# Reciprocals of the softmax sums at the end of a step, and normalisation first in the next

## The diff under test

On VectorE the reciprocals of the sums of a head move from between the two rotations of the next-but-one step to the end of the step in which its exponentials are taken. On ScalarE the normalisation moves to the head of its step, ahead of the scan's decays and of the evictions of the values. The arithmetic stays as it was.

```diff
@@ ScalarE
                     for s in range(STEPS):
+                        if main and 2 <= s < H2 + 2:
+                            normalised(s - 2)
                         decays(s)
                         if main and s < H2:
                             if s % G2 == 0:
@@
                         if 2 <= s < H2 + 2:
-                            normalised(s - 2)
                             for kt in range(T):
                                 a = A_AT["turn", s - 2, kt]
@@ VectorE
                             rope_in(s, 0)
-                        if 2 <= s < H2 + 2:
-                            inverse_sums(s - 2)
                         if s < H2:
                             rope_in(s, 1)
@@
                         for i in units:
                             scan(i)
+                        if 1 <= s <= H2:
+                            inverse_sums(s - 1)
```

## What the kernel has to compute

```python
q = q * cos + _rotate_half(q) * sin
k = k * cos + _rotate_half(k) * sin
scores = jnp.einsum('bhqd,bhkd->bhqk', q, k) / math.sqrt(HD)
scores = jnp.where(causal[None, None], scores, jnp.finfo(jnp.float32).min)
probs = jax.nn.softmax(scores.astype(jnp.float32), axis=-1).astype(q.dtype)
out = jnp.einsum('bhqk,bhkd->bhqd', probs, v)
```

## The kernel as it stood

| | |
|---|---|
| time, median of 3 (lowest, highest) | 3114.4 us (3113.07, 3115.52) |
| profiled execution: its own time | 3116.63 us |
| profiled execution: its span | 3114.8 us |
| busy: TensorE, VectorE, ScalarE, GpSimd | 74%, 68%, 44%, 45% of the span |
| reciprocals of the sums, L1491 | 64, median 178 ns |
| normalising on ScalarE, L1044 | 256 tiles, busy 122.6 us |
| mean granted clock of TensorE | 0.848 of full speed |

### Profiler output for the unedited kernel

The page is one execution under the profiler, slowest core; times in us unless marked ns, Lnnn a source line. Parts: engine busy times, 40 slices in busy tenths (PEclk is TensorE's granted clock), DMA queues, the critical chain, the costliest instruction groups (busy, mean ns, idle before and its releaser), DMA issues. The chain is left out here.

```text
span 3114.8 us, 30492 instructions
## 1 busy us (share of the span) xinstructions
PE 2310.6 (74%) x10448; PEld 1017.7 (33%) x10448; DVE 2105.3 (68%) x2852; ACT 1373.8 (44%) x2408; POOL 1389.0 (45%) x720
## 2 busy tenths in 40 slices
PE   2455886677668678777868779778767868589979
PEld 0112223333333312334434322334434322244544
DVE  3896868878857477777775667777775758465531
ACT  4322455544445226454453326544454316345432
POOL 0464103757558401376665700276674710133321
PEclk8667797888878869889988869799987969799979
DMA  2114212323232331112212140121211150011111
GB/s 80 46 49 100 52 15 68 102 95 122 75 128 95 135 64 15 42 61 69 75 45 84 63 99 12 35 75 62 74 55 62 45 136 12 14 68 55 68 41 41
DMA packets 64461, 205.10 MB, mean 66 GB/s; under 512 B 9696, under 2 KB 25568, under 8 KB 47664
## 3 DMA queue, kind: packets, MB, share of 16 engines
q1 hardware_dynamic: 45872, 169.53, 18.0%
q10 hardware_dynamic: 18432, 33.56, 3.9%
HBM read 160.99 MB, written 37.49 MB: 64 GB/s over the span
## 5 line engine op out<-in xcount | busy, mean ns | idle before, releaser
L1196 POOL TENSOR_TENSOR region<-region 128x1024 f32<-128x1024 f32 x128 | 363.4, 2844 | 133.0 <-DMA region<-xd_d 112.0
L1479 DVE TENSOR_TENSOR_SCAN region<-region 128x1024 f32<-128x1024 f32 x128 | 386.2, 3017 | 17.6 <-POOL region L1196 17.3
L1397 DVE TENSOR_REDUCE nm<-PS 128x1 f32<-128x512 f32 x512 | 328.9, 682 | 94.0 <-PE PS L596 84.4
L349 PE MATMUL PS<-ht,pair 128*128 128x512 bf16 x768 | 307.6, 400 | 105.0 <-DVE region L1526 76.4
L964 ACT ACTIVATE region<-PS 128x1024 f32<-128x1024 f32 x256 | 250.8, 1023 | 275.1 <-PE PS L608 274.8
L350 PE MATMUL PS<-ht,pair 128*128 128x512 bf16 x768 | 307.4, 400 | 0.0
L351 PE MATMUL PS<-ht,pair 128*128 128x512 bf16 x768 | 305.0, 397 | 0.0
L1218 POOL TENSOR_TENSOR region<-region 128x512 bf16<-128x512 f32 x128 | 180.0, 1426 | 262.2 <-ACT region L1074 262.2
L1483 DVE TENSOR_TENSOR region<-region 128x1024 f32<-128x1024 f32 x128 | 265.6, 2075 | 4.4
L742 PE MATMUL PS<-identf,region 128*128 128x128 f32 x640 | 118.6, 319 | 186.4 <-ACT region L1044 160.6
L1181 POOL TENSOR_TENSOR ys<-ys,region 128x1024 f32<-128x1024 f32 x96 | 249.5, 2600 | 4.6 <-DVE region L1483 4.6
(11 more groups left out here) (198 smaller groups left out, 4890.2 us busy)
## 6 DMA issues: line engine op xcount, KB each, us to landing
pair<-pair_d SPq DMA_DIRECT2D x72, 1024.0 KB, 4.9
region<-xd_d ACTq DMA_DIRECT2D x128, 256.0 KB, 3.9
pair<-chunks SPq DMA_DIRECT2D x24, 1024.0 KB, 7.0
pair_d<-pair SPq DMA_DIRECT2D x24, 1024.0 KB, 4.8
region<-stk_d SPq DMA_DIRECT2D x96, 128.0 KB, 6.0
stk_d<-region SPq DMA_DIRECT2D x20, 384.0 KB, 7.5
xt<-x SPq DMA_DIRECT2D x4, 1024.0 KB, 6.7
region<-region SPq DMA_DIRECT2D x32, 128.0 KB, 4.0
```

The lines of the kernel that those rows point to most:

```text
L349: nc.tensor.matmul(dst, l(0), r(0), start=start, stop=False)
L1196: nc.gpsimd.tensor_tensor(bx_at(i), du[:, NE * u:NE * (u + 1)], bb[:, s % 2].unsqueeze(1).to_broadcast([P, NE, S]), ALU.mult).then_inc(s_[ ...
L1397: nc.vector.tensor_reduce(nm1[:, c % 2, i:i + 1], src, AX.X, ALU.max, negate=True).then_inc(*Af.one())
L1479: nc.vector.tensor_tensor_scan(flat, da[:, k].rearrange("p e n -> p (e n)"), flat, 0.0, ALU.mult, ALU.add).then_inc(*own.one())
```

## A guess before measuring

Four engines pass a head round in a ring, the bound differing by step. Second and third pass gain 3 us each, the first 6, the last about nothing: 12 us, to 3102 us, with 3084 to 3118 us 8 times in 10.

## Timing with the edit

The kernel needs nearly the same time, 0.19% more.

Measured in turns with the kernel before, the changed kernel took 3123.2 us (median of 20 runs, 3117.2 to 3129.7), the kernel before 3118.0 us (3113.1 to 3124.7): ratio 1.0019, 95% interval 1.0013 to 1.0026. The change made the kernel slower by 5 to 6 us, where 3102 us had been forecast. The profiled execution has a span of 3121.4 us; TensorE is busy 73%, VectorE 67%, ScalarE 44%, GpSimd 45% of it, and the mean granted clock is 0.850. None of these shares tells what happened. The waits do.

The account below looks back on a forecast made before the run.

Parts of the forecast that it names:

- Ordinary steps give 0.35 us each, in every pass: In an ordinary step TensorE's turn waits 0.35 us for normalised tiles; about eight a pass give 2.8 us.
- The step after a values step gives 1.6 us: After a values step, VectorE's first turned eviction comes 1.6 us earlier, three times a pass.
- A values step costs 1.9 us, as ScalarE evicts the values only after normalising: In values steps VectorE waits for ScalarE's first eviction, now behind 1.92 us of normalising; three a pass cost 5.7 us.
- The first step without a projection gives 1 us: In each pass, the first step with no projection gains about 1 us.
- The first pass gains 6 us: Normalising behind weight copies and decays gives about 1 us in each of twelve steps: 12 - 5.7 = 6 us.
- VectorE's wait for the exponentials is hidden: VectorE's wait for the last exponentials falls mostly where it waits for TensorE anyway; no size given.
- The bank that the turn waits for is one of two, freed by the first rotation: After a values step the turn needs the bank the rotation ahead of the reciprocals frees; part of the 1.6 us gain.
- The way to the slower side: Late values evictions lower TensorE's clock, reciprocals delay first rotations: 3 us in twelve values steps, 3124 us; slower chance 0.12.

Follow-up runs that it names:

- both edits: Changed kernel with ScalarE's old order put back and 240 matmuls with overwritten results added in TensorE's idle time (second and third pass): 3094.3 us, ratio 0.9927 to before.

## Afterwards

### Why the prediction was wrong

The forecast was 3102 us, 12 us faster; measured was 3123.2 us against 3118.0 us, a ratio of 1.0019. The whole loss lies in the two middle passes, which run the scan beside the attention: they grew by 14.2 and 14.5 us. The main cause is TensorE's granted clock there. The change lets TensorE finish its turns and scores sooner, but the next projection still waits for an eviction that stands behind the scan on VectorE. So the idle time directly ahead of the projection grew (1.48 to 6.15 us at one place), and the projection ran at 1.2 instead of 2.4 GHz, 13 matmuls in 5.3 us where there had been 25. Of 26 projections in these passes 14 started slowly (a granted clock of 0.5 to 0.7), where it had been 7. With 240 meaningless matmuls put into that idle time, and nothing else changed, one started slowly and the kernel took 3102.1 us, 20 us less than with the change alone. With the same turn made late without work 13 started slowly and it took 3124.9 us: nothing was gained. The second cause is the values that ScalarE evicts later: with its old order alone put back the kernel took 3110.3 us, 12 us less, and with both edits 3094.3 us.

What a slow projection costs depends on what follows it. Before the change two such steps (steps 6 of both middle passes) took 15.1 and 15.2 us, hardly more than the 15.0 us of a like step with a fast projection, as the scan piece and its product on VectorE took 3.5 us behind it instead of 5.0 us. In the changed kernel, where these steps took 16.8 us, scan and product took 4.6 us. So part of the loss goes through the scan's neighbours, and no run separates that part.

- **Ordinary steps give 0.35 us each, in every pass: the step that failed.** In the last pass they gave 0.56 us each. In the second and third, steps 6, 10 and 14 grew by 1.7 us each instead, step 3 by 2.6 us, and steps 7, 11 and 15 by 0.3 us. The forecast carried an earlier turn through to the end of the step without asking what TensorE would then wait for, and at what clock it would come back. The trace of before held the hint: the projections waited 96.2 us for turned evictions, with single waits up to 5.5 us, and in some steps of that trace the first rotation already came 4.2 us after the row maxima instead of 2.5 us (in one step at 2296.78 us after 2292.61 us, its projection behind 4.46 us of idle time).
- **The step after a values step gives 1.6 us: failed as well.** The first turned eviction did move, from 13.7 to 12.6 us after the row maxima. But the scan behind it then waited 0.52 us for GpSimd's input and took 3.33 us instead of 2.28 us beside GpSimd's additions. The step grew by 0.6 us; neither ScalarE's old order nor the added matmuls took this back. The Trainium skill, page "SBUF — State Buffer", section "Who interferes with whom", says that only one pair of ports, shared by VectorE and GpSimd, makes engines block each other. The longer scan beside a busy GpSimd would fit that, but before the change the same step's scan, wholly beside the same two additions, took 2.28 us, and no run here isolates it.
- **A values step costs 1.9 us, as ScalarE evicts the values only after normalising: right in mechanism and nearly in size**, for the two middle passes. The first eviction came 2.2 us later, two of the three steps of a pass grew by 1.6 us and the first by 1.2 us. With ScalarE's old order alone put back the two fell by 2.2 us. In the last pass, which has no decays, the forecast set the same cost against its gains and came to about nothing; there it costs nothing, the values steps shrank by 0.56 us too, and the pass gained 8.1 us.
- **The first step without a projection gives 1 us: right** in the middle passes, where it went from 12.8 to 11.5 us; in the last it gave nothing (12.3 us both times).
- **The first pass gains 6 us: not settled.** It gained 4.9 us between its row maxima in one trace, and three other traces with the same code in this pass say 6 to 10 us.
- **VectorE's wait for the exponentials is hidden: right in the last pass.** It is 2.00 us a step there, and the first rotation comes 3.8 instead of 2.5 us after the row maxima, yet those steps became shorter. In the middle passes with the added matmuls it was this wait that set the first rotation, at 3.2 us; there the steps were still 1 us shorter than before the change.
- **The bank that the turn waits for is one of two, freed by the first rotation: wrong.** The code has a ring of three banks there. The turn needs a bank that was freed earlier; the projection needs the one that the second turned eviction frees, and that one bounds the step.
- **The way to the slower side** named the granted clock, but as a consequence of the late values, and at 12 in 100. It was the direct consequence of what was forecast as the gain. That its 3124 us lies so near the measured 3123.2 us is luck: it took 3 us for each of twelve values steps, and those of the middle passes grew by 1.2 to 1.6 us, those of the last shrank.

By sizes, the second and third pass were forecast at -3 us each and came out at +14 us each; the last at 0 and came out at -8 us. With the change in the first and last pass alone the kernel took 3095.8 us, 20.5 us faster than before.

### What to carry to other kernels

An engine that gets its input sooner can merely move its idle time to its next wait. For TensorE ask which work stands behind that new idle time: here the long projection at half clock cost more than the shorter wait ahead of the turns gave. When a ring of engines has several kinds of steps, or passes with and without other work beside them, follow the change through each kind to the next step's first matmul, and consider applying it only where it pays.

### What the runs showed that was not expected

- Work without meaning made the kernel faster than before: 12 or 20 matmuls of 384 columns a step, in idle time of 4.1 to 6.2 us, brought 3122 to 3102 us, and the steps concerned from 16.8 to 13.9 us.
- Idle time in front of the last turn did the same harm as idle time in front of the projection: after 6.24 us idle and one transposed tile the granted clock of the projection was 0.51.
- The scan's product on VectorE (128x1024, f32) took 1.22 or 1.23 us in all 75 cases of the traces before and after the change where no instruction of GpSimd ran beside it. In the 181 others it mostly took 2.0 to 2.1 or 3.2 us. A shift of a us in the schedule changed which.
